# Message stage of a graph network: ranks for eight items at once, sum by source partly inside the stage

## The edit

- Ranks: for eight items at once, one triangular product over nine times 49 columns and eight products with ones that carry the counts on, into a fresh bank; the running start of each tile of sources is kept in SBUF (`BASE`) and added by VectorE.
- One-hots of destinations: the relative numbers go to DRAM once (`item_rows`) and come back as rows broadcast to all partitions, eight items per transfer; VectorE compares four items at once with the partition's number. The turning on TensorE and its copy on ScalarE are gone; the edge weight is applied by ScalarE in the copy out of PSUM.
- Edges in two regions: blocks 0 to 424, and the rest, each sorted by source by itself. The pair tables are made in the message loop (groups 2 to 16 of 110).
- Sum by source: 131 groups of four items for the first region and 126 for the second. From group of eight number 64 on, 2 or 3 groups of four per group of eight run inside the message loop, 115 in all; 142 come after it. It adds directly into x.
- The message loops on GpSimd, TensorE, VectorE and ScalarE are unrolled.

Added lines are shown, cut to the core; most of the removed loops are those of the kernel above.

```diff
+    E1 = EC * 64
+    NBA = E1 // P
+    NBB = NBLK - NBA
+    E2 = E - E1
+    BASE2 = (NBA + 1) * P
+    MIX0, MIX1 = NBA // 8, -(-(NBA + T - 1) // 8)
+    QUADS = [-(-(n + 2 * T - 1) // 4) for n in (NBA, NBB)]
+    NQ = sum(QUADS)
+    NPR = 2 * NQ
...
+        ROW_AT = (2, 7, 8, 9, 14, 15, 16)
+        SUM_AT = NBA // 8 + 11
+        RATE = 5
+        def quads_by(n):
+            return min(QUADS[0], max(0, n + 1 - SUM_AT) * RATE // 2)
+        EARLY = quads_by(NB8 - 1)
+        def sum_bank(pr):
+            return 5 + pr % 3 if pr < 2 * EARLY else pr % 8
+        def bank_user(pr):
+            return max([k for k in range(max(0, pr - 16), pr) if sum_bank(k) == sum_bank(pr)], default=None)
...
+        def quad_loads(eng, which, q0, n):
+            v = table_offsets(which, ROW_SB[:, 2 * q0:2 * (q0 + n)], BASE2 // P + NBB - 1)
+            for q in range(q0, q0 + n):
+                if q >= 4:
+                    eng.wait_ge(z("s_mm"), 4 * (q - 3))
+                for k in range(2):
+                    eng.dma_start(QG[q % 4][:, 2 * k:2 * k + 2, :],
+                                  msgs[bass.ds(v[2 * (q - q0) + k] * P, 2 * P), :].rearrange("(p s) w -> p s w", s=2)
+                                  ).then_inc(z(f"sorted_in{q % 4}"), 16)
...
+            for n in range(NB8):
+                if n >= 2:
+                    sp.wait_ge(z("m_oht"), 8 * (n - 1))
+                sp.dma_start(ROWB[:, n % 2, :], row1(item_rows[8 * n:8 * n + 8, :].rearrange("i j -> (i j)"), 8 * P)
+                             ).then_inc(z(f"row_in{n % 2}"), 16)
+                if n == SUM_AT:
+                    sp.wait_ge(z("table_set"), 2)
+                    landed(sp, 8 * MIX1)
+                    sp.wait_ge(z("msg_pad"), 48)
+                for q in range(quads_by(n - 1), quads_by(n)):
+                    quad_loads(sp, SP_, q, 1)
+            landed(sp, NI)
+            for q in range(EARLY, NQ):
+                if q % 2 == 0:
+                    quad_loads(sp, SP_, q, 1)
+            sp.wait_ge(z("s_mm"), 4 * NQ)
+            sp.dma_start(B2B[:], row1(b2.rearrange("e d -> (e d)"), NE * D)).then_inc(z("b2_in"), 16)
...
-            with pool.Fori(0, NI, U) as i0:
-                for u in range(U):
-                    pool.wait_ge(z("m_row"), i0 + u + 1)
-                    pool.wait_ge(z("m_idx"), i0 + u + 1)
-                    pool.sem_inc(z("turn"), 1)
-                    pool.wait_ge(z("const"), CONST)
-                    g.indirect_dma_start(msgs, bass.IndirectOffsetOnAxis(ap=PIDX[:, u:u + 1], axis=0),
-                                         G[:, u, :], None, bounds_check=E - 1, oob_is_err=False
-                                         ).then_inc(z(f"ring_dma{u}"), 16)
-            pool.wait_ge(z("m_mm"), NI)
+            pool.wait_ge(z("msg_pad"), 48)
+            for i in range(NI):
+                u = i % U
+                if i % 8 == 0:
+                    pool.wait_ge(z("m_idx"), i // 8 + 1)
+                    pool.wait_ge(z("m_src"), i // 8 + 1)
+                pool.wait_ge(z("m_row"), i + 1)
+                g.indirect_dma_start(msgs, bass.IndirectOffsetOnAxis(ap=PIDX[:, i % 32:i % 32 + 1], axis=0),
+                                     G[:, u, :], None, bounds_check=BASE2 + E2 - 1, oob_is_err=False
+                                     ).then_inc(z(f"ring_dma{u}"), 16)
...
-                for u in range(U):
+            act.wait_ge(z("rec_used"), NIT)
+            act.wait_ge(z("rec_in"), 9 * 16)
+            act.wait_ge(z("msg_pad"), 48)
+            for i in range(NI):
+                u = i % U
+                act.wait_ge(z("m_mm"), i + 1)
+                if i >= U:
+                    act.wait_ge(z(f"ring_dma{u}"), 16 * (i // U))
+                a.activation(G[:, u, 0:D], ps[i % 3][:, 0:D], ACT.Copy, scale=WT[:, i:i + 1]).then_inc(z("m_row"), 1)
+            landed(act, NI)
+            act.wait_ge(z("table_set"), 2)
+            for q in range(EARLY, NQ):
+                if q % 2 == 1:
+                    quad_loads(act, ACT_, q, 1)
...
+            for k in range(NIT):
+                ins = v.tensor_scalar(RD[:, k, :], RF[:, k, 0, :], ATC[:, k:k + 1], None, ALU.subtract)
+            ins.then_inc(z("rd_set"), 1)
...
+            def in_columns(a_, n):
...
+            def in_columns(a_, n):
+                return a_.rearrange("p (j o) -> p j o", o=1).to_broadcast([P, a_.shape[1], n])
+            def tile_hots(n):
+                v.tensor_tensor(BOH8[n % 2][:, 0:8, :], per_column(IOTA[:, 0:T], 8), in_columns(SB[:, 8 * n:8 * n + 8], T),
                                 ALU.is_equal).then_inc(z("m_boh"), 1)
-                for u in range(U):
+            def node_hots(n, h):
+                k = 2 * n + h
+                if h == 0:
+                    v.wait_ge(z(f"row_in{n % 2}"), 16 * (n // 2 + 1))
+                if k >= 2:
+                    v.wait_ge(z("m_mm"), 4 * (k - 1))
+                v.tensor_scalar(OHT[:, 4 * h:4 * h + 4, :].rearrange("p s n -> p (s n)"),
+                                ROWB[:, n % 2, 4 * h * P:4 * (h + 1) * P], PCOL, None, ALU.is_equal
+                                ).then_inc(z("m_oht"), 4)
+            def targets(n):
+                bank = ps[3 + n % 2]
+                v.wait_ge(z("m_rank"), n + 1)
+                if n:
+                    v.wait_ge(z("m_free"), n)
+                if n == MIX1:
+                    step(v.tensor_tensor(BASE[:, 0:T], BASE[:, 0:T], DELTA[:, 0:T], ALU.add))
+                step(v.tensor_tensor(RANKS, bank[:, 0:8 * T].rearrange("p (j t) -> p j t", t=T),
+                                     per_column(BASE[:, 0:T], 8), ALU.add))
+                v.tensor_tensor(BASE[:, 0:T], BASE[:, 0:T], bank[:, 8 * T:9 * T], ALU.add).then_inc(z("m_free"), 1)
+                if MIX0 <= n < MIX1:
+                    step(v.tensor_tensor(MIXT, per_column(DELTA[:, 0:T], 8),
+                                         in_columns(SEL[:, 8 * (n - MIX0):8 * (n - MIX0) + 8], T), ALU.mult))
+                    step(v.tensor_tensor(RANKS, RANKS, MIXT, ALU.add))
+                step(v.tensor_tensor(RANKS, RANKS, BOH8[n % 2][:, 0:8, :], ALU.mult))
+                step(v.tensor_reduce(POS, RANKS, AX.X, ALU.add))
+                v.tensor_tensor(PIDX[:, n % 4 * 8:n % 4 * 8 + 8], POS, OUT_OF[:, 8 * n:8 * n + 8], ALU.add
+                                ).then_inc(z("m_idx"), 1)
+            def sources(n):
+                u0 = n % 2 * 8
+                if n >= 2:
+                    for u in range(u0, u0 + 8):
+                        v.wait_ge(z(f"ring_dma{u}"), 16 * (n // 2))
+                v.tensor_copy(G[:, u0:u0 + 8, D + 1], SRCI[:, 8 * n:8 * n + 8]).then_inc(z("m_src"), 1)
...
+            def s_relative(q):
+                v.wait_ge(z(f"sorted_in{q % 4}"), 32 * (q // 4 + 1))
+                v.tensor_tensor(RELQ[:, q % 4 * 4:q % 4 * 4 + 4].rearrange("p (k s) -> p k s", s=2),
+                                QG[q % 4][:, :, D + 1].rearrange("p (k s) -> p k s", s=2),
+                                in_columns(CSP[:, 2 * q:2 * q + 2], 2), ALU.subtract).then_inc(z("s_rel"), 1)
+            def s_onehots(q):
+                v.wait_ge(z("s_rel"), q + 1)
+                if q >= 2:
+                    v.wait_ge(z("s_mm"), 4 * (q - 1))
+                v.tensor_tensor(SOH[:, q % 2 * 4:q % 2 * 4 + 4, :], per_column(IOTA[:], 4),
+                                in_columns(RELQ[:, q % 4 * 4:q % 4 * 4 + 4], P), ALU.is_equal).then_inc(z("s_oh"), 1)
+            offs = [None] * NPR
+            def s_add(pr):
+                v.wait_ge(z("s_mm"), 2 * pr + 2)
+                if pr:
+                    v.wait_ge(z("s_add"), pr)
+                acc = XACCf[:, bass.ds(offs[pr], D + 1)]
+                v.tensor_tensor(acc, acc, ps[sum_bank(pr)][:, 0:D + 1], ALU.add).then_inc(z("s_add"), 1)
+            def s_quad(q, end):
+                if q % 2 == 0 or q == EARLY:
+                    n = min(4 - 2 * (q % 2), NPR - 2 * q)
+                    offs[2 * q:2 * q + n] = table_offsets(DVE_, ROW_SA[:, 2 * q:2 * q + n], (T - 1) * (D + 1))
+                if q + 1 < end:
+                    s_onehots(q + 1)
+                s_add(2 * q)
+                if q + 2 < end:
+                    s_relative(q + 2)
+                s_add(2 * q + 1)
+            def s_begin(q):
+                s_relative(q)
+                s_onehots(q)
+                s_relative(q + 1)
+            tile_hots(0)
+            tile_hots(1)
+            side = pair_tables()
+            for n in range(NB8):
+                node_hots(n, 0)
+                node_hots(n, 1)
+                targets(n)
+                if n + 2 < NB8:
+                    tile_hots(n + 2)
+                sources(n)
+                if n >= 2:
+                    assert next(side, False) == (n in ROW_AT)
+                for q in range(quads_by(n - 1), quads_by(n)):
+                    if q == 0:
+                        s_begin(0)
+                    s_quad(q, EARLY)
```

(179 more changed lines are left out.)

243 lines of the change are left out of this document (88 added, 155 removed).

## The computation

```python
def _L0_gnn_ref(x, values, row, col):          # row = src, col = dst here
    msgs = values[:, None] * x[col]
    return jax.ops.segment_sum(msgs, row, num_segments=6250)

x = x + _L0_gnn_ref(_layernorm(x), edge_weight, src, dst)
x = x + _L0_ffn_ref(_layernorm(x)[None], ...)[0]
x = x + _L1_gnn_ref(_layernorm(x), ..., src, dst)
x = x + _L1_ffn_ref(_layernorm(x)[None], ...)[0]
```

## Baseline

| | before |
|---|---|
| time, median of 3 | 5624.63 us |
| profiled execution, its own time | 5620.16 us |
| its span in the trace | 5618.2 us |
| TensorE / VectorE / ScalarE / GpSimd busy | 80% / 53% / 19% / 54% |
| first to last start of a message scatter | 173.7 us to 1298.5 us |
| mean granted TensorE clock, share of full | 0.769 |

### Profiler output for the unedited kernel

The page is one execution under the profiler, slowest core; times in us unless marked ns, Lnnn a source line. Parts: engine busy times, 40 slices in busy tenths (PEclk is TensorE's granted clock), DMA queues, the critical chain, the costliest instruction groups (busy, mean ns, idle before and its releaser), DMA issues.

```text
span 5618.2 us, 73915 instructions
## 1 busy us (share of the span) xinstructions
PE 4501.3 (80%) x15739; PEld 2852.3 (51%) x15740; DVE 2955.6 (53%) x11320; ACT 1091.1 (19%) x3235; POOL 3031.8 (54%) x2966
## 2 busy tenths in 40 slices
PE   0788888887996799999958888888788888888268
PEld 0455555555775578888723333333433333334267
DVE  7767677766777621111155555555555555554841
ACT  5344444440000632222210000000200000001321
POOL 0577777772001023333357777777477777775413
PEclk9888888889998699999955656665765665666679
DMA  2222222226886434444353333333233333333202
GB/s 82 75 98 97 97 98 98 97 97 210 257 262 198 142 90 113 111 108 110 86 165 105 105 106 106 105 105 106 81 105 106 105 105 106 105 105 92 92 18 32
DMA packets 302348, 629.32 MB, mean 112 GB/s; under 512 B 58754, under 2 KB 140035, under 8 KB 301966
## 3 DMA queue, kind: packets, MB, share of 16 engines
q0 software_dynamic: 153728, 378.30, 23.3%
q1 hardware_dynamic: 114958, 186.80, 10.6%
q10 hardware_dynamic: 33408, 61.31, 3.3%
HBM read 459.51 MB, written 174.51 MB: 113 GB/s over the span
## 4 chain that ended last, share of the span: by engine, by line
PE 36%; issue 6%; DVE 5%; DVEq 1%; DMA 1%; ACT 1%; SPq 0%; POOL 0%; POOLq 0%; ACTq 0%
PE bank L1529 31%; PE bank L1484 2%; PE bank L1495 1%; DVE reg_b L1111 1%; PE bank L1456 1%; DVEq L258 1%; DVE reg_a L1096 1%; DVE small L739 0%; DVE work L1258 0%; DMA conv_rows<-work 0%; PE bank L1517 0%; DVE small L1217 0%; DVE work L1292 0%; ACT reg_b L597 0%; SPq L407 0%
## 5 line engine op out<-in xcount | busy, mean ns | idle before, releaser
L1529 PE MATMUL bank<-work,reg_a 128*128 128x257 f32 x3520 | 1855.6, 635 | 425.5 <-DVE reg_a L1096 147.6
L531 POOL DMA_INDIRECT work<-conv_rows,tables x1760 | 1665.0, 946 | 650.0 <-issue 414.6
L1529 PEld LDWEIGHTS bank<-work,reg_a 128*128 128x128 f32 x3520 | 814.0, 284 | 1466.4 <-DVE reg_a L1096 937.2
L1111 DVE TENSOR_TENSOR reg_b<-reg_b,bank 128x257 f32 x1760 | 744.3, 423 | 821.1 <-PE bank L1529 809.4
L488 POOL DMA_INDIRECT messages<-work,small x880 | 857.7, 975 | 318.1 <-issue 161.9
L1421 PE MATMUL bank<-reg_b,work 128*128 x1760 | 748.9, 515 | 0.3
L1096 DVE TENSOR_SCALAR reg_a<-iota,tables 128x128 f32<-128x128 f32 x1760 | 506.7, 288 | 274.5 <-issue 201.8
L1437 PE MATMUL bank<-work,reg_b 128*128 128x257 f32 x1856 | 436.5, 387 | 58.1 <-DVE reg_b L996 58.1
L513 POOL DMA_INDIRECT residual_rows<-work,slot_t x112 | 178.2, 1591 | 477.9 <-DVE work L1080 309.2
L630 ACT COPY work<-bank 128x256 f32<-128x256 f32 x880 | 328.2, 373 | 480.6 <-PE bank L1421 454.1
L1437 PEld LDWEIGHTS bank<-work,reg_b 128*128 128x128 f32 x1856 | 343.6, 190 | 151.1 <-DVE reg_b L996 105.5
(11 more groups left out here) (293 smaller groups left out, 4685.5 us busy)
## 6 DMA issues: line engine op xcount, KB each, us to landing
work<-messages SPq DMA_DIRECT2D x232, 258.0 KB, 3.2
work<-messages ACTq DMA_DIRECT2D x232, 258.0 KB, 3.2
reg_a<-in_L_ffn_W_dram SPq DMA_DIRECT2D x56, 1024.0 KB, 5.3
work<-conv_rows,tables POOLq DMA_INDIRECT x1760, 2.8
messages<-work,small POOLq DMA_INDIRECT x880, 2.5
conv_rows<-work SPq DMA_DIRECT2D x14, 896.0 KB, 4.1
reg_b<-in_L_ffn_W_dram SPq DMA_DIRECT2D x8, 1024.0 KB, 12.0
residual_rows<-reg_a SPq DMA_DIRECT2D x7, 896.0 KB, 4.1
```

The source lines that it names most:

```text
L531: g.indirect_dma_start(G[:, u, 0:D], None, table, bass.IndirectOffsetOnAxis(ap=SRCI[:, i:i + 1], axis=0)).then_inc(z(f"ring_dma{u}"), 16)
L1111: v.tensor_tensor(acc, acc, ps[i % 8][:, 0:D + 1], ALU.add).then_inc(z(f"{tag}_add"), 1)
L1529: pe.matmul(ps[i % 8][:, 0:D + 1], OHP[:, i % (2 * OHN), :], G[:, u, 0:D + 1], start=True, stop=True).then_inc(z(f"{tag}_mm"), 1)
```

## Measured

Faster: a run takes 3.3% less time than it did.

The changed kernel takes 5439.29 us (median of 8 runs, 5437.14 to 5442.82) against 5623.21 us for the kernel before (8 runs, 5619.06 to 5626.27). The ratio is 0.9674, with a 95% interval of 0.9664 to 0.9685: 184 us less. The span of the profiled execution went from 5618.2 to 5436.6 us.

The account below looks back on a forecast made before the run. GpSimd was taken to bound the message stage (880 scatters, about 1122 us), with the TensorE-bound sum by source on the path behind it. 5625 - 183 (sum) - 17 (start, memset, addition) + 5 (price) gave about 5430 us, range 5385 to 5490 us.

Parts of the forecast that it names:

- GpSimd paces the stage: Message stage: 880 scatters at 1.275 us on GpSimd need about 1122 us of the stage's 1126 us, before and after.
- the cheaper ranks and one-hots were hidden: Message stage: the work per item taken from TensorE, VectorE and ScalarE was nearly hidden already behind GpSimd's scatters.
- the gap of 0.30 us behind a scatter: GpSimd's own issue time after each scatter, about 0.30 us; unrolling and fewer waits should not shrink it.
- The sum by source: Behind the message stage: 142 groups of four at 2.04 us, 290 us instead of 473 us, 183 us less.
- The start and the addition by GpSimd: Tables by source leave the start, about 10 us less; memset and first GpSimd addition go, about 7 us less.
- The price in the stage: Last 46 groups of eight: tight for VectorE and TensorE, which wait for each other; 5 us likeliest, up to 60 us.
- The way to the other side: Last 46 groups of eight: nothing overlaps, costing 235 us, time about 5660 us; chance of slower 0.03.

## Review

### Why the prediction was right

The forecast was 5430 us, from 5385 to 5490 us; the time is 5439 us. The main cause is the one that it named. GpSimd paces the message stage: from one scatter of 128 rows to the next, 880 of them, it takes 1.28 us before and 1.31 us after, and never waits for another engine. The change puts 115 of 257 groups of the sum by source into the time that TensorE and VectorE have to spare beside those scatters. Between the last scatter and the end of the sum 485.8 us became 311.2 us, 175 us of the 182 us by which the profiled span shrank. With the whole sum behind the stage the changed kernel took 5665 us, 226 us more, and was slower than the kernel before by 0.65%.

- That GpSimd paces the stage, and that the cheaper ranks and one-hots were hidden: right. With the rebuilt ranks and one-hots alone, the whole sum behind the stage, VectorE's busy time in the stage fell from 792 to 403 us and the stage went from 1124.8 to 1132.6 us. One more scatter for every eight items, 110 in all, added 148 us to the changed kernel and 155 us to the kernel before, 1.3 to 1.4 us each in the early part of the stage and in the late one; nothing of them was absorbed.
- That the gap of 0.30 us behind a scatter is no matter of the loop or of its waits: right. Unrolled, and with one wait per item instead of several, GpSimd was idle 268.0 us between scatters, against 268.1 us before; each single gap is 0.30 or 0.31 us in both.
- The sum by source, forecast 183 us shorter: 175 us. The forecast took 473 us for 232 groups of four, 2.04 us each, but that window ends before the last six of them (1810 of 1856 matmuls); the whole is 485.8 us. The changed kernel pays 311.2 us for 142. In both, 9.5 us pass between the start of the last scatter and the first product of the sum, which do not shrink with the number of groups. From there a group took 2.05 us before and takes 2.12 us now; TensorE waits 0.22 us instead of 0.17 us per group for the one-hots, and why is not shown.
- The start and the addition by GpSimd, forecast 17 us less together: 38 us, mis-sized twice. The tables by source were put at about 10 us; from the totals by source to the copy of the records it took 31.0 us before, with three trips of 6.3 us that turn a table into a row, and 3.5 us after, and the first scatter starts 24.9 us earlier. GpSimd's addition over x was put at its first chunk, 3.7 us, and with the memset at 7 us. Put back alone, as a pass that leaves x unchanged, it cost 19 us. In the trace 14 us of that are VectorE operations of 0.2 us that last up to a whole chunk of the pass, four of them before the layer norm can begin (11 us) and a fifth a little later (3 us); the other 4 us are not explained. The traces of before and after differ by 13 us behind the sum. The memset gave nothing back: GpSimd did it from 1299.4 to 1305.8 us, within the 9.5 us that pass before the sum's first product with it and without it.
- The price in the stage, put at 5 us: 31 us, the size that was furthest off. With the whole sum behind the stage it is 8 us, so about 23 us came with the 115 groups that were moved in. Its form was other than forecast, too. The prediction looked for waits of the engines for each other in the second half, and there are none that reach GpSimd. The scatters themselves grew from 857.7 to 888.8 us: one whose start falls into a VectorE operation with two SBUF operands is longer by what is left of that operation 0.13 us after the start. The product with one-hots did this to 41 of the 42 scatters that met it. With the ranks left in PSUM, so that one operand comes from there, it did it to none of 55, and the kernel took 5430.6 us. The one-hots of destinations and of the sum still do it, for about 18 us in the changed kernel.
- That the total is off by only 9 us is in part luck, since errors of terms that have nothing to do with each other cancel: 21 us more gained than forecast at both ends, 26 us more paid in the stage, and 8 us less gained in the sum.
- The way to the other side, nothing overlapping in the last 46 groups of eight at 235 us, did not come about: a group of eight there takes 8 x 1.34 us, and GpSimd's idle time before its scatters is the same as without the sum (293.1 and 293.0 us, the first wait included).

The Trainium skill, SBUF — State Buffer, section "SBUF: two separate sides", says that VectorE and GpSimd share one pair of SBUF ports as an exclusive lock held for a whole instruction, which a VectorE operation takes with two SBUF inputs, against a GpSimd operation that reads SBUF, or in a two-port mode. A count over the 880 scatters agrees for two SBUF inputs: 12.7 us were added where the product with one-hots had 13.0 us left to run. Where the page says that whoever starts first has the pair and the other fully blocks, the traces agree in part: of ten such operations that began between 0.04 us before a scatter's start and 0.13 us after it none made it longer. But a scatter that has begun is still held from 0.13 us after its start, and one-hots of the sum that began 0.03 us or more after a scatter's start ran their usual 0.69 us beside it.

### What to carry to other kernels

Where one engine's fixed cost per item sets the pace, making the other engines' work per item cheaper gains nothing by itself; it gains what can then be moved in from behind the stage. Price the two parts apart: here the rebuilt kernel with the whole sum behind the stage was 0.65% slower than the kernel before, and moving 115 of its 257 groups into the stage brought 226 us. Beside GpSimd scatters, give a VectorE operation one operand from PSUM where the layout allows it (for the ranks this brought 9 us), and keep short VectorE operations on the path away from long GpSimd ones. When a forecast divides a window's time by a count, check that the window holds them all.

### What was not expected of the hardware

- A GpSimd scatter of 128 rows is held by VectorE at one point, about 0.13 us after its start. Of 495 scatters with no VectorE operation running at that point 3 were longer than 0.97 us by over 0.03 us; of 42 with a two-operand SBUF product running, 41.
- A tensor_scalar with one tensor operand, from bf16 to f32 in SBUF, also held 53 of 68 scatters. It is not a matter of the bf16: the f32 one of the kernel before (L949, 0.35 us) held the 23 scatters that it met when it had begun at least 0.156 us before them and ran on past the point, but had little left by then, so that the longest scatter there is 1.034 us against 1.491 us in the changed kernel. When it began 0.15 us or less before a scatter, the scatter kept its 0.97 us, and the operation itself took up to 0.41 us. Timeline of the kernel before, VectorE and GpSimd, at the longest scatter:

```profile
704.50 0.35 DVE L949 TENSOR_SCALAR work<-iota,tables 128x128 f32<-128x128 f32 x1
704.66 1.03 POOL L488 DMA_INDIRECT messages<-work,small  x1 [0.30 <-ACT work L630]
```

- An operation on 49 columns can take 3.6 us instead of 0.2 us when GpSimd works on a chunk of 1792 columns beside it, and tensor_scalar is held up there as well as tensor_tensor, while the statistics of the layer norm keep their time.
